# Groups 3 to 8 of an adjacency product: the last two blocks of every chunk, not of every second one, as high and low parts, with GpSimd's subtraction in four steps of 256 columns

## The diff under test

The last two blocks of every chunk of groups 3 to 8 are now taken as parts (`is_split` loses its condition on odd chunks), 72 chunks instead of 36. The `hi` and `lo` parts of `gated` are made for all 12 pieces instead of 6. The two buffers are kept, so GpSimd may begin a chunk when TensorE has finished the chunk two before it. The subtraction of 128x1024 becomes four of 128x256; TensorE still waits for the last of them.

```diff
+    LO_PARTS = 4
...
-            GS = NC // 2 * SB * D
+            GS = NC * SB * D
...
-        adj_split = Steps(sem("adj_split"), ["hi", "lo"])
+        adj_split = Steps(sem("adj_split"), ["hi", *(f"lo{k}" for k in range(LO_PARTS - 1)), "lo"])
...
         def is_split(q):
-            return QS <= q < QX and q % 2 == 1
+            return QS <= q < QX
 
         def split_nth(q):
-            return (q - QS) // 2
+            return q - QS
...
             def split_gated(m):
 
-                n = 2 * m + 1
+                n = m
...
                 if k >= SPLITS:
-                    pool.wait_ge(chunk_summed, q - 2 * SPLITS + 1)
+                    pool.wait_ge(chunk_summed, q - SPLITS + 1)
                 pool.tensor_copy(hi, late).then_inc(adj_split.sem, 1)
                 pool.wait_ge(adj_split.sem, adj_split.at(k, "hi"))
-                pool.tensor_tensor(lo, late, hi.bitcast(F32), ALU.subtract).then_inc(adj_split.sem, 1)
-
-            for m in range(NC // 2):
+                for k in range(LO_PARTS):
+                    cols = slice(k * HS // LO_PARTS, (k + 1) * HS // LO_PARTS)
+                    pool.tensor_tensor(lo[:, cols], late[:, cols], hi[:, cols].bitcast(F32), ALU.subtract).then_inc(adj_split.sem, 1)
+
+            for m in range(NC):
                 split_gated(m)
...
-            pool.wait_ge(adj_split.sem, adj_split.all((QX - QS) // 2))
+            pool.wait_ge(adj_split.sem, adj_split.all(QX - QS))
...
                         if late == 0:
-                            pe.wait_ge(gated_split.sem, gated_split.at(c // 2, "lo"))
+                            pe.wait_ge(gated_split.sem, gated_split.at(c, "lo"))
                             pe.wait_ge(adj_split.sem, adj_split.at(k, "lo"))
-                        b, cols = c // 2 * SB + late, slice(late * PW, (late + 1) * PW)
+                        b, cols = c * SB + late, slice(late * PW, (late + 1) * PW)
```

## The computation

```python
# N = 6144, D = 128, all float32
h = relu(layernorm(x))
x_norm = layernorm(h) * g_in + b_in
gate = second column of one_hot(argmax(softmax(x_norm @ Wn + bn + gumbel)))
view2 = (adj * gate[:, None] * gate[None, :]) @ x_norm        # 6144 x 6144 by 6144 x 128: the stage of the change
f = sigmoid(concat([x_norm, view2]) @ Wg + bg)
x = x + layernorm(f * (x_norm @ W1 + b1) + (1 - f) * (view2 @ W2 + b2) + h) * g_out + b_out
H = relu(layernorm(x)) @ W.T + b;  s = H @ a_s;  r = H @ a_r
e = leaky_relu(adj * s + adj * r.T, 0.2)
x = x + softmax(where(adj > 0, e, -9e15)) @ H                 # the second layer
```

## Where the time went without the edit

| what | us |
|---|---|
| time, median of 3 runs (lowest to highest) | 1482.71 (1482.13 to 1485.75) |
| time of the profiled execution | 1482.31 |
| its span | 1480.5 |
| TensorE busy | 1432.6 (97%) |
| VectorE busy | 1207.1 (82%) |
| ScalarE busy | 983.4 (66%) |
| GpSimd busy | 435.7 (29%) |
| float32 matmuls of the adjacency product (line 915, x1008) | 448.2 |
| GpSimd's subtraction for `lo` (line 508, x36) | 86.2 |

### One profiled run, no edit

The page is one execution under the profiler, slowest core; times in us unless marked ns, Lnnn a source line. Parts: engine busy times, 40 slices in busy tenths (PEclk is TensorE's granted clock), DMA queues, the critical chain, the costliest instruction groups (busy, mean ns, idle before and its releaser), DMA issues.

```text
span 1480.5 us, 24998 instructions
## 1 busy us (share of the span) xinstructions
PE 1432.6 (97%) x8921; PEld 1116.4 (75%) x9013; DVE 1207.1 (82%) x1671; ACT 983.4 (66%) x1113; POOL 435.7 (29%) x239
## 2 busy tenths in 40 slices
PE   5999999999999999789999999999999999999999
PEld 3555555555555444779999999999999999999998
DVE  5666456655554768899999999999999999999991
ACT  3333211111111223789999999999999999999995
POOL 0000044444541100043333333333333333333330
PEclk9999999999999999999999999999999999999999
DMA  7999899988889998545555555555555555555500
GB/s 253 298 294 313 288 349 320 324 317 325 315 322 371 391 353 304 202 145 179 178 178 180 184 186 186 179 181 184 183 180 183 185 183 182 178 177 179 184 17 8
DMA packets 114388, 338.19 MB, mean 228 GB/s; under 512 B 9632, under 2 KB 58784, under 8 KB 89760
## 3 DMA queue, kind: packets, MB, share of 16 engines
q1 hardware_dynamic: 82656, 312.37, 62.1%
q10 hardware_dynamic: 31680, 25.17, 5.1%
HBM read 321.77 MB, written 15.73 MB: 228 GB/s over the span
## 4 chain that ended last, share of the span: by engine, by line
PE 84%; ACT 6%; DVE 6%; issue 3%; ACTq 0%; DMA 0%; DVEq 0%
PE psum L1054 34%; PE psum L915 24%; PE psum L1042 13%; ACT probT L734 3%; PE psum L989 2%; PE psum L928 1%; PE psum L997 1%; PE psum L913 1%; PE psum L911 1%; PE psum L912 1%; ACT scratch L590 1%; DVE scratch L1282 1%; PE psum L1029 1%; DVE moments L1139 1%; PE psum L947 1%
## 5 line engine op out<-in xcount | busy, mean ns | idle before, releaser
L1054 PEld LDWEIGHTS psum<-feats,probT 128*128 128x128 f32 x4416 | 514.3, 192 | 41.7 <-ACT probT L734 29.0
L1054 PE MATMUL psum<-feats,probT 128*128 128x128 f32 x4416 | 527.6, 276 | 6.8 <-ACT probT L734 3.7
L915 PE MATMUL psum<-ring_mem,gated 128*128 128x512 f32 x1008 | 448.2, 592 | 0.9 <-DVE gated L1272 0.9
L915 PEld LDWEIGHTS psum<-ring_mem,gated 128*128 128x128 f32 x1008 | 189.2, 190 | 205.9 <-issue 200.5
L734 ACT ACTIVATE probT<-psum 128x1024 f32<-128x1024 f32 x288 | 288.0, 1016 | 20.0 <-PE psum L1042 8.0
L524 POOL TENSOR_SCALAR mask<-stage 128x1024 uint8<-128x1024 f32 x46 | 127.4, 2769 | 373.1 <-DVE lows L1460 373.1
L524 POOL TENSOR_SCALAR mask<-early 128x1024 uint8<-128x1024 f32 x44 | 121.8, 2769 | 252.2 <-DVE lows L1460 252.2
L1042 PE MATMUL psum<-ident,stage 128*128 128x128 f32 x1152 | 141.7, 273 | 0.4 <-ACT stage L725 0.4
L725 ACT ACTIVATE stage<-stage,lows 128x3072 f32<-128x3072 f32 x48 | 137.0, 2854 | 0.0
L1042 PEld LDWEIGHTS psum<-ident,stage 128*128 128x128 f32 x1152 | 128.0, 141 | 6.7 <-issue 5.6
L1042 PE MATMUL psum<-ident,early 128*128 128x128 f32 x1056 | 129.9, 273 | 0.0
(11 more groups left out here) (142 smaller groups left out, 1630.2 us busy)
## 6 DMA issues: line engine op xcount, KB each, us to landing
ring_mem<-in_adj_cols_dram SPq DMA_DIRECT2D x144, 1024.0 KB, 6.2
early<-in_adj_dram SPq DMA_DIRECT2D x72, 512.0 KB, 4.2
stage<-in_adj_dram SPq DMA_DIRECT2D x72, 512.0 KB, 4.3
early<-in_adj_dram SPq DMA_DIRECT2D x24, 1024.0 KB, 4.9
stage<-in_adj_dram SPq DMA_DIRECT2D x24, 1024.0 KB, 4.9
early<-in_adj_dram SPq DMA_DIRECT2D x48, 256.0 KB, 2.9
stage<-in_adj_dram SPq DMA_DIRECT2D x48, 256.0 KB, 2.9
scratch<-carry ACTq DMA_DIRECT2D x12, 768.0 KB, 8.0
```

The costliest lines, as they stand in the source:

```text
L915: mm = pe.matmul(acc0[g % 3], gated[:, c * CB + j, :], slot0[:, j, :], start=c == 0 and j == 0, stop=stop)
L1054: mm = pe.matmul(acc1[j % 2], probT[u % 2][:, t * P:(t + 1) * P], feats[:, blk, :], start=blk == 0, stop=blk == NT - 1)
```

## A guess before measuring

GpSimd, never idle, was to bound groups 3 to 8 in TensorE's place: 3.8 us a chunk plus 0.25 for VectorE against 3.61, so 72 x (4.05 - 3.61) = +32 us, at 1515 us, range 1488 to 1536.

## On the chip

| what | before, us | after, us |
|---|---|---|
| time, median (lowest to highest) | 1482.69 (1482.13 to 1485.75, 4 runs) | 1518.15 (1517.6 to 1519.44, 4 runs) |
| span of the profiled execution | 1480.5 | 1515.8 |
| TensorE has issued the last block of group 8 and starts the next matmul | 451.96 | 487.24 |

What follows compares the result with a forecast made beforehand.

Steps and rivals of the forecast that it cites:

- GpSimd can't run ahead with two buffers: Groups 3 to 8: with GpSimd's chunk above TensorE's 3.44 us and two buffers, TensorE will wait before the third block.
- What TensorE is offered: Groups 3 to 8: a split block takes 0.69 instead of 0.86 us; 72 more save TensorE at most 12.5 us.
- GpSimd's own time: Cast and four subtraction steps per chunk: 3.8 us taken, between 3.5 (fixed part overlaps) and about 4.1 (no overlap).
- What VectorE costs GpSimd: Groups 3 to 8: GpSimd and VectorE hold each other up, estimated at 0.25 us more a chunk.
- The prediction's two parts for 72 chunks: GpSimd's own chunk, 3.8 against 3.61 us, and VectorE's interference, 0.25 us a chunk; together +32 us.
- The step that was too simple: Four subtraction steps of 256 columns make 2.92 against 2.35 us and give VectorE four gaps to slip into.
- VectorE's epilogue had slack: VectorE's epilogue in the stage comes later by some us, which its slack covers.
- a way to a faster kernel, 1471 us: Steps overlap fully, VectorE costs nothing, GpSimd keeps to 3.45 us a chunk, TensorE gains its offer; chance of faster 0.08.
- Forecast 4.05 us a chunk and +32 us: Groups 3 to 8: 72 x (4.05 - 3.61) = +32 us, and nothing after the stage gives it back.

## Looking back

### Why the change made the kernel slower, and how far the prediction saw it

**Main cause.** In groups 3 to 8 the change asks one split of GpSimd (a cast and the subtraction) for each chunk instead of one for every two, and GpSimd needs more time for it than TensorE for the chunk. Its casts lie 4.17 us apart where TensorE and its epilogue pieces had needed 3.61 a chunk, and TensorE waits for the last subtraction step. With two of the four subtraction steps left out, and everything of TensorE kept, the kernel took 1473.79 us instead of 1518.15, 8.9 us under the kernel before. That run also rules out that TensorE, the transfers or the second layer cost the time. A third pair of buffers changed nothing (1517.3 us): the rate was short, not the distance between the engines. The prediction gave as a reason for the wait also that GpSimd can't run ahead with two buffers; that part of the reason had no effect. The four steps alone, on the old number of chunks, changed nothing either (1482.36 us).

**What TensorE is offered.** The prediction said that a block as three float32r matmuls costs 0.69 instead of 0.86 us, 12.5 us for 72 blocks. TensorE's pace showed this when GpSimd was unloaded: 3.10 us for a chunk of two blocks of either kind, against a computed 2 x 0.86 + 2 x 0.69 = 3.10. Of the 12.5 us, 8.9 reached the end; late epilogues (TensorE waited 3.8 us for them in the profiled execution) and a spell at a lower granted clock (0.67 over 5 us, right after a gap of 2.15 us) were seen to take part of the rest, which was not accounted for in full.

**GpSimd's own time.** It was put at 3.8 us a chunk, between bounds of 3.5 (the fixed part of each step fully hidden) and 4.1 (the rows it was added up from, 1.04 + 0.08 + 4 x 0.73, give 4.04). It was 3.85. Four steps of 256 columns took 2.79 us against 2.35 for one of 1024; a single one was recorded with about 0.73 us, so neighbours overlap by some 0.04 us only.

**What VectorE costs GpSimd.** This was an estimate of 0.25 us a chunk. It was 0.31 (4.17 less 3.86). With VectorE's tile operations cut to 8 of 128 columns, the other values left old, the casts came at 3.86 us almost throughout and the kernel took 1497.84 us. By that run 20.3 of the 35.5 us are VectorE's interference, and 15.2 are there without it. The prediction's two parts for 72 chunks, 14 us (3.8 against 3.61) and 18 us of interference, stood in the same proportion, each a little small. The Trainium skill states the mechanism (SBUF — State Buffer, section "🔬 SBUF: two separate sides"): VectorE and GpSimd share one pair of ports under a lock that is held for a whole instruction, taken by VectorE operations in a two-port mode or, against a GpSimd operation that reads SBUF as here, with two SBUF inputs. The traces agree: VectorE's statistics of four 128x128 tiles took 0.87 us in the busiest stretch as elsewhere, and its operations on two 128x512 SBUF tiles took 1.1 to 1.5 us beside GpSimd instead of 0.69.

**The step that was too simple.** The prediction counted the four steps as a cost alone: more fixed time, and four gaps for VectorE to slip into. It did say that VectorE's epilogue had slack, and with four steps this held: TensorE waited only 0.3 us in all for VectorE's normalisations before the transposes, as before the change. But the slack holds only thanks to the gaps. With the subtraction in one piece GpSimd's chunk fell to 3.42 us, and yet the kernel took 1566.69 us, 48.5 more than the change. Small VectorE operations then got in only one per GpSimd instruction (four normalisations took 6.79 instead of 1.11 us), and TensorE stood up to 8.82 us before the transposes that need them, eight waits and 61.0 us in all, and the granted clock fell to 0.50 in such a gap, so that the split blocks behind it took 2.71 instead of 1.46 us. The prediction named a way to a faster kernel, 1471 us, with two conditions: full overlap of the steps, and no cost from VectorE. No run has both. What the whole subtraction shows is that a shorter GpSimd chunk by itself isn't enough.

**The sum.** Forecast 4.05 us a chunk and +32 us, measured 4.17 and +35.5. Multiplying 70 x (4.17 - 3.61) gives 39; about 4 of these were paid from the lead GpSimd had before, as its last cast then began 8.8 us ahead of the matmul that used it and now 4.8. The forecast was too low for the chunk and left the lead out, two errors of opposite sign, so by luck its sum is closer than its terms.

### What to carry to other kernels

Before more work is handed to an idle helper engine, compare its time per unit with the pace of the unit that it must keep up with, not its share of the span: 29% busy hid that there were 3.47 us of work for every 7.2, and 3.85 for every 3.4 is too much. A deeper buffer doesn't mend a rate. Where two engines shut each other out per instruction, the length of the instruction is a setting of its own: short steps cost the helper a little (0.43 us here) and keep the other engine's chain of small operations from falling behind, so try both lengths at the load that is wanted, since at half the load they measured the same.

### What the runs showed of the hardware

- A chain of small VectorE operations beside a GpSimd engine that never idles gets about one operation in per GpSimd instruction: four normalisations of 128x128 took 6.79 us beside subtractions of 2.35 and casts of 1.04 us, 3.13 us beside steps of 0.7 and a cast of 1.03 us, and 1.11 us beside an idle GpSimd.
- GpSimd's loss in turn was larger with short steps: up to 4.47 us for four steps that take 2.79 alone, against at most 2.71 for one that takes 2.35.
- TensorE, at the full granted clock, stood for 8.82 us; the granted clock was 0.50 from 316 to 324 us (the gap ended at 320.30) and full from 326 us on, and six `float32r` matmuls took 2.71 us instead of 1.46.
- Four adjacent GpSimd subtractions of 128x256 that wait for nothing took 2.79 us, one of 128x1024 took 2.35: 0.15 us for each further instruction.
